# Token and projection stages as one pipeline over uniform tiles, and a quarter of the decay product on VectorE

## The chip, the core and the metric

The kernel runs on one core of a Trainium2 chip. The metric is the device time of one execution in microseconds (us). The engines are PE (TensorE, matrix products; PEld is its weight load), DVE (VectorE), ACT (ScalarE), POOL (GpSimd) and SP (SyncE, which here only issues DMAs). They run side by side, each in the order of its own instructions, and hand over by semaphores.

## The reference

32 images of 38 tokens each (36 patches, two class tokens) pass one layer with 256 channels: patch embedding with layer norm, a recurrent cell, causal attention with rotary positions, and a mixture of 8 experts of which each token takes 2. The parts that the change touches are the first two:

```python
tok = einsum('bnd,de->bne', patches, W) + b            # 768 -> 256
h = layernorm(concat([cls, tok]) + pos_embedding) * gamma + beta
xp = silu(einsum('btd,ed->bte', layernorm(h), W_in))
k, v, q = proj(W_k), proj(W_v), proj(W_q)              # 8 heads x 32
beta = sigmoid(proj(W_beta) + b_beta)
def step(S, inp):                                      # 38 steps, one after the other
    kn = k / (norm(k) + 1e-6)
    delta = v - einsum('bhij,bhj->bhi', S, kn)
    S = tanh(beta[..., None] * S + delta[..., None] * kn[..., None, :])
    Sq = einsum('bhij,bhj->bhi', S, q)
    return S, Sq * silu(Sq)
```

## The kernel before

All 1216 tokens lie in ten tiles of 128 rows (32 images by 4 steps; the last tile has 64 rows). The stages follow each other, with a barrier between two. PSUM has eight banks.

`tokens_stage` (L100) makes the tokens. SP loads six 128x128 blocks of patches per tile (L141, L150), PE multiplies them with `tok_w` (L169), POOL adds positions and bias ahead (L157), DVE adds both (L235) and normalises twice, in batches of 2, 4 and 4 tiles (`GROUPS`), for each batch with a square root on ScalarE (L274). POOL also clears the tables `keys_by_group` and `queries_by_group`, 9728 columns each (L159). PE turns each tile (L178), ScalarE copies it to `zT` (L279), PE multiplies it with W_in in chunks of 512 tokens (L187), and ScalarE's tanh with a DVE multiply make the silu (L286, L264).

`projections_stage` (L317) follows `PLAN`, a list written out by hand that mixes four groups of images for keys and queries ("k") with ten tiles for values and beta ("v"). Keys and queries are products of 304 columns (L395); the sums of squares come from a product with a block matrix (L424), then a square root (L472), a reciprocal (L508) and a product (L511). SP scatters both into their tables (L358). Values and beta are one product of 512 columns per tile (L404). DVE adds the bias (L489), ScalarE takes the tanh of beta and splits the values in three bf16 parts together with DVE and POOL (L443, L450, L502, L455, L531), and SP stores the parts in one DMA (L362) and the beta in four (L366) to memory. DVE's next bias add in the same buffer (ring of 3) waits until these stores have landed.

`scan_stage` (L542) runs the 38 steps. The state lies in two halves `S[a]` of 128x1024. Per step and half PE gets the retrieved values (L681, on top of the values product L675), DVE masks them to delta (L660), PE multiplies delta with the turned keys (L699) into four banks, POOL has meanwhile multiplied beta with the state into `new_state` (L620), DVE subtracts the banks from it in place (L665) and ScalarE's tanh makes the new state (L627). PE also turns the next keys (L708) and multiplies the state with the queries (L689). ScalarE copies that output to one of two buffers (`out`, L640), which SP stores (L580). SP brings beta (1 MB per step, L314) and values (L308) in four steps ahead. Its queue per step is:

```python
ahead(t + AHEAD - 1)   # values, then (after POOL's product) beta
store(t - 2)           # waits for ScalarE's copy
load(t - 3)            # waits until that store has landed, loads it back (L585)
```

ScalarE's `out(t)` waits until the store of step t - 2, which used the same buffer, has landed (L639), and PE's `outs` waits for ScalarE's copy (L687).

## Time and profile before

| | |
|---|---|
| median of 3 runs | 924.72 us (923.55 to 929.36) |
| profiled execution | 924.69 us, of which the span from first to last instruction is 922.9 us |
| granted PE clock, mean | 0.861 |
| PE busy | 673.7 us (73%) |
| DVE busy | 375.9 us (41%) |
| ACT busy | 291.1 us (32%) |
| POOL busy | 325.7 us (35%) |

The granted clock is PE's speed as a share of 2.4 GHz; 0.50 is its lower level, 1.2 GHz. Busy times of different engines overlap. An engine's share over the whole span mixes stages with different limits, so the rows further down are mostly of single stages. "PEq", "POOLq" and "SPq" are the sequencers of the engines; L56 is the barrier between two stages.

### The profile page before, as it was taken

Reading aid. Unit: us, or ns where it says so; the run is one execution under the profiler, and the core shown is the slowest. Engines: PE = TensorE matmul, PEld = TensorE weight load, DVE = VectorE, ACT = ScalarE, POOL = GpSimd, SP = SyncE. Lnnn points to the kernel's source line nnn. Section 1 sums busy time; section 2 is a strip of 40 time slices with the busy share of each in tenths; the row PEclk is TensorE's granted clock in tenths of the full one; section 3 lists DMA queues with packets and bytes.
Section 4 is the critical chain, followed back from the end, with each engine's and each line's share of the span. In section 5 each row is a group of like instructions: output and inputs, shape, how many; then the busy total and the mean of one; then the engine's idle time right before and its main releaser. Section 6 shows DMA issues by size and latency. Waiting matters only on the chain. (4 is left out here: it accounts for less than half of the span.)

```text
span 922.9 us, 15030 instructions
## 1 busy us (share of the span) xinstructions
PE 673.7 (73%) x5388; PEld 444.6 (48%) x5389; DVE 375.9 (41%) x743; ACT 291.1 (32%) x601; POOL 325.7 (35%) x259
## 2 busy tenths in 40 slices
PE   5374866168888888855959888550399999999940
PEld 4353542124444444443737777450267667666730
DVE  3645331526666565544455666352011111111113
ACT  0002532225555555564014544220122222222200
POOL 4500000149999898800365662005200000000026
PEclk9587967559999999977988999755599999999985
DMA  8000111389898988550000000198110011011014
GB/s 330 18 17 0 56 46 53 113 273 284 264 282 268 282 265 258 167 176 0 1 13 2 1 0 0 57 419 372 51 29 28 28 35 33 24 34 34 17 50 129
DMA packets 58337, 104.07 MB, mean 113 GB/s; under 512 B 16880, under 2 KB 46704, under 8 KB 53168
## 3 DMA queue, kind: packets, MB, share of 16 engines
q1 hardware_dynamic: 56432, 98.42, 32.5%
q0 software_dynamic: 1856, 4.98, 1.7%
q8 instruction: 32, 0.52, 0.2%
q14 instruction: 17, 0.14, 0.0%
HBM read 77.27 MB, written 23.63 MB: 109 GB/s over the span
## 5 line engine op out<-in xcount | busy, mean ns | idle before, releaser
L620 POOL TENSOR_TENSOR new_state<-beta,state 128x1024 f32<-128x1024 f32 x76 | 180.4, 2375 | 43.0 <-POOLq L56 21.7
L665 DVE TENSOR_TENSOR new_state<-new_state,ps 128x1024 f32<-128x1024 f32 x76 | 92.8, 1221 | 74.5 <-PE ps L699 73.5
L627 ACT ACTIVATE state<-new_state 128x1024 f32<-128x1024 f32 x76 | 80.3, 1056 | 80.8 <-DVE new_state L665 80.8
L1538 DVE TENSOR_TENSOR hidden<-ps,gate 128x352 f32<-128x352 f32 x52 | 27.3, 525 | 166.4 <-ACT gate L1522 166.4
L1583 POOL DMA_INDIRECT y_rows<-y_slots,slot_hi x10 | 10.0, 999 | 241.0 <-PEq L56 238.2
L1482 PE MATMUL ps<-expert_wd,hiddenT 128*128 (+1 forms) x312 | 76.8, 388 | 1.0 <-ACT hiddenT L1515 1.0
L1469 PE MATMUL ps<-expert_wg,xT_tile 128*128 x208 | 72.2, 471 | 0.6 <-ACT xT_tile L1506 0.6
L1469 PE MATMUL ps<-expert_wu,xT_tile 128*128 x208 | 71.2, 466 | 0.0
L699 PE MATMUL ps<-delta,keys_turned 32*128 32x256 f32 x608 | 56.1, 437 | 16.9 <-DVE delta L660 16.0
L1482 PEld LDWEIGHTS ps<-expert_wd,hiddenT 128*128 128x128 f32 (+1 forms) x312 | 55.2, 190 | 15.4 <-issue 9.9
L689 PE MATMUL ps<-state,queries_by_group 128*32 128x256 f32 x608 | 49.3, 397 | 11.3 <-ACT o_buf L640 10.0
L1522 ACT ACTIVATE gate<-ps 128x352 f32<-128x352 f32 x52 | 24.1, 463 | 91.2 <-PE ps L1469 91.2
L1469 PEld LDWEIGHTS ps<-expert_wu,xT_tile 128*128 128x128 f32 x208 | 40.2, 193 | 22.5 <-issue 1.0
L681 PE MATMUL ps<-state,keys_by_group 128*32 128x256 f32 x608 | 50.9, 408 | 0.0
L699 PEld LDWEIGHTS ps<-delta,keys_turned 32*128 32x128 f32 x608 | 26.2, 188 | 50.4 <-issue 47.6
L1040 POOL TENSOR_TENSOR k_masked<-k_rot,head_mask_t 128x304 f32<-128x304 f32 x64 | 50.2, 814 | 0.0
L1469 PEld LDWEIGHTS ps<-expert_wg,xT_tile 128*128 128x128 f32 x208 | 38.6, 196 | 18.5 <-issue 2.7
L1513 ACT ACTIVATE hiddenT<-ps 128x640 f32<-128x640 f32 x26 | 18.3, 703 | 79.0 <-PE ps L1460 79.0
L708 PE MATMUL ps<-ident,keys_by_group 128*32 128x128 f32 x608 | 27.1, 300 | 19.4 <-PEq L56 19.4
L660 DVE TENSOR_TENSOR delta<-ps,same_head 128x256 f32<-128x256 f32 x76 | 32.0, 421 | 19.7 <-PE ps L681 18.5
L1447 PE MATMUL ps<-ident,x_tile 128*128 128x128 f32 x52 | 10.2, 279 | 38.2 <-DMA x_tile<-x_slots 38.2
L169 PE MATMUL ps<-tok_w,beta 128*128 128x256 f32 x120 | 31.0, 425 | 6.2 <-DMA beta<-in_xT 6.2
(212 smaller groups left out, 1106.8 us busy)
## 6 DMA issues: line engine op xcount, KB each, us to landing
beta<-beta_rows SPq DMA_DIRECT2D x38, 1024.0 KB, 8.6
o_full<-o_buf SPq DMA_DIRECT2D x38, 256.0 KB, 8.2
expert_wd<-in_wd SPq DMA_DIRECT2D x1, 6144.0 KB, 33.2
expert_wg<-in_wg SPq DMA_DIRECT2D x8, 704.0 KB
expert_wu<-in_wu SPq DMA_DIRECT2D x8, 704.0 KB
beta<-in_xT SPq DMA_DIRECT2D x10, 384.0 KB, 5.1
x_slots<-empty_slot SPq DMA_DIRECT2D x1, 3328.0 KB, 11.9
x_tile<-x_slots SPq DMA_DIRECT2D x26, 128.0 KB, 2.0
```

The costliest lines, as they stand in the source:

```text
L169: mm = pe.matmul(ps[:, PROJ + i % 4, 0:E], xt[i % RING][:, c, :], w[:, c, :], start=(c == 0), stop=(c == DC - 1))
L620: pool.tensor_tensor(Tb[a][:], beta[t % AHEAD][:, HALF * W * a:HALF * W * (a + 1)], S[a][:], ALU.mult).then_inc(t_ready[a], 1)
L627: act.activation(S[a][:], Tb[a][:], ACT.Tanh).then_inc(s_ready[a], 1)
L660: dve.tensor_tensor(blocks(D[a][:]), blocks(ps[:, R + a, 0:W]), mask[:].rearrange("q (h i) -> q h i", i=1).broadcast_to([P, NH_CELL, NCELL ...
L665: dve.tensor_tensor(tb, tb, ps[:, U:U + HALF, W * a:W * a + W], ALU.subtract).then_inc(a_ready[a], 1)
L681: mm = pe.matmul(ps[32 * b:32 * b + 32, R + a, 0:W], columns(kbd, t, HALF * a + b), S[a][:, W * b:W * b + W], start=False, stop=True)
L689: mm = pe.matmul(ps[32 * b:32 * b + 32, O, W * a:W * a + W], columns(qbd, t, HALF * a + b), S[a][:, W * b:W * b + W], start=True, stop=True)
L699: mm = pe.matmul(ps[:, U + b, W * a:W * a + W], kts[rows, t % 2, a, :], D[a][rows, :], start=True, stop=True)
L1040: mul = pool.tensor_tensor(km[:, s, c, k], keys.broadcast_to([P, HG, T]), mask.broadcast_to([P, HG, T]), ALU.mult)
L1469: mm = pe.matmul(ps[:, bank + k, 0:HALF], xT[:, s, i * P:(i + 1) * P], w[:, ds(e, 1), i, k * HALF:(k + 1) * HALF].rearrange("q a n -> q (a ...
L1482: mm = pe.matmul(ps[:, Y, 0:E], hT[0:w, 1 - s, j, :], wd[0:w, ds(e, 1), j, :].rearrange("q a n -> q (a n)"), start=(j == 0), stop=(j == FULL))
L1538: dve.tensor_tensor(h[:, s, k * HALF:(k + 1) * HALF], ps[:, U + k, 0:HALF], g[:, s, k * HALF:(k + 1) * HALF], ALU.mult).then_inc(h_ready, 1)
```

## The change

The tokens and projections stages become one `front_stage` over ten equal tiles (the last is filled up with zero rows; the two steps too many go to spare rows in memory). In each iteration every engine works on tiles of different age. Keys and queries are one product of 512 columns per tile with tokens in rows. DVE turns them in blocks of 32x32, and ScalarE writes them into the tables with four copies each, every one with a mask of one group as its scale, so the tables need no clearing and no scatter. The tables' layout is now [step, image, group, head]. Square roots and inverse roots are powers on POOL; silu is one ScalarE function. Values and beta are stored in one DMA each per tile.

In the scan POOL multiplies 768 of the 1024 columns of each half, and DVE the other 256, after delta. The values product is one product over 96 rows for each half instead of four over 12, and the keys are turned by one transpose for each half instead of four products. An output is stored in two DMAs, and loaded back once per tile (four steps) in four DMAs. The beta load waits for DVE's subtraction. The later stages treat the last tile as full: rows without a token get spare slots, and the last tile is written out in two DMAs. One ScalarE copy of three per pair in the attention goes.

The diff, cut to its core (SP, PE, DVE, ACT and POOL of the front, then the scan):

```diff
+            def tile(i):
+                s = i % RING
+                if i >= RING:
+                    sp.wait_ge(xw_done, i - RING + 1)
+                sp.dma_start(x[:, s], d["xT"][i]).then_inc(x_in[s], 16)
+                if i >= RING:
+                    sp.wait_ge(h_ready, i - RING + 1)
+                sp.dma_start(add[:, s], d["t_pos"][i]).then_inc(pos_in[s], 16)
+
+            def store(i):
+                s = i % V
+                tokens = slice(STEPS * i, STEPS * i + STEPS)
+                sp.wait_ge(b_ready, i + 1)
+                sp.dma_start(beta_rows[tokens].rearrange("t i e -> i t e"), vb[:, s]).then_inc(b_out[s], 16)
+                sp.wait_ge(p2_ready, i + 1)
+                sp.dma_start(v_rows[tokens].rearrange("t i a e -> i t (a e)"),
+                             parts[:, s].rearrange("p a e -> p (a e)")).then_inc(v_out[s], 16)
...
+            tokens(0)
+            pe.wait_ge(tab_in, 48)
+            for i in range(1, NT + 2):
+                if i < NT:
+                    tokens(i)
+                if i - 1 < NT:
+                    turn(i - 1)
+                if i == 1:
+                    pe.wait_ge(wi_in, 16)
+                if i == 2:
+                    pe.wait_ge(wp_in, 64)
+                if i >= 2:
+                    keys_queries(i - 2)
+                if i - 1 < NT:
+                    cell_input(i - 1)
+                if i >= 2:
+                    values(i - 2)
...
+            def sums(i):
+                s, k = i % 2, min(i, 1)
+                dve.wait_ge(add_ready, i + 1)
+                dve.wait_ge(xw_done, i + 1)
+                dve.tensor_tensor(h_all[:, i], ps[:, XW + s, 0:E], add[:, i % RING], ALU.add).then_inc(h_ready, 1)
+                dve.wait_ge(h_ready, i + 1)
+                dve.bn_stats(stats[:, s, 0], h_all[:, i]).then_inc(st_ready, 1)
+                dve.wait_ge(st_ready, 2 * i + 1)
+                dve.bn_aggr(mv[:, s, 0], stats[:, s, 0]).then_inc(mv_ready, 1)
+                dve.wait_ge(mv_ready, 2 * i + 1)
+                dve.scalar_tensor_tensor(out=scaled[:, s], in0=h_all[:, i], scalar=mv[:, s, 0, 0:1], in1=gamma[:, k],
+                                         op0=ALU.subtract, op1=ALU.mult).then_inc(g_ready, 1)
...
+                dve.wait_ge(g_ready, i + 1)
+                dve.wait_ge(rs_ready, 2 * i + 1)
+                dve.scalar_tensor_tensor(out=h_all[:, i], in0=scaled[:, s], scalar=rs[:, s, 0:1], in1=shift[:, k],
+                                         op0=ALU.mult, op1=ALU.add).then_inc(h0_ready, 1)
...
+            def keys(i):
+                s = i % 2
+                dve.wait_ge(sq_ready, i + 1)
+                dve.tensor_reduce(ss[:, s], sq[:, s].rearrange("p (h j) -> p h j", h=NH_CELL), AX.X, ALU.add).then_inc(ss_ready, 1)
+                if i >= 2:
+                    dve.wait_ge(q_out, i - 1)
+                dve.transpose(qT[:, s], ps[:, KQ + s, E:]).then_inc(qt_ready, 1)
+                dve.wait_ge(nrm_ready, i + 1)
+                dve.reciprocal(kr[:, s, 1], kr[:, s, 0]).then_inc(rn_ready, 1)
+                dve.wait_ge(rn_ready, i + 1)
+                per_head = kr[:, s, 1].rearrange("p (h a) -> p h a", a=1).broadcast_to([P, NH_CELL, NCELL])
+                dve.tensor_tensor(kn[:, s].rearrange("p (h j) -> p h j", h=NH_CELL),
+                                  ps[:, KQ + s, 0:E].rearrange("p (h j) -> p h j", h=NH_CELL), per_head, ALU.mult
+                                  ).then_inc(kn_ready, 1)
...
+                dve.transpose(kT[:, s], kn[:, s]).then_inc(kt_ready, 1)
...
+            for i in range(NT + 3):
+                if i >= 3:
+                    if i == 3:
+                        dve.wait_ge(wp_in, 64)
+                    biased(i - 3)
+                if i < NT:
+                    sums(i)
+                if i >= 3:
+                    rest0(i - 3)
+                if i < NT:
+                    tokens(i)
+                if 2 <= i < NT + 2:
+                    keys(i - 2)
```

```diff
+            def blocks(i, src, ready, dst, done):
...
+                for n in range(B4):
+                    cp = act.activation(dst[:, STEPS * i:STEPS * i + steps, :, n], tiles, ACT.Copy, scale=own[:, n:n + 1])
...
+            for i in range(NT + 3):
+                if 1 <= i < NT + 1:
+                    copy_out(i - 1)
+                if i >= 3:
+                    part0(i - 3)
+                    decays(i - 3)
+                    blocks(i - 3, kT, kt_ready, kbd, k_out)
+                if 2 <= i < NT + 2:
+                    squares(i - 2)
+                if i >= 3:
+                    part1(i - 3)
+                if 1 <= i < NT + 1:
+                    silu(i - 1)
+                if i < NT:
+                    normalised(i)
...
+                if 2 <= i < NT + 2:
+                    blocks(i - 2, qT, qt_ready, qbd, q_out)
```

```diff
+            def deviation(i, k):
+                s = i % 2
+                pool.wait_ge(mv_ready, 2 * i + k + 1)
+                pool.tensor_scalar(ve[:, s, k:k + 1], mv[:, s, k, 1:2], EPS_LN, None, ALU.add).then_inc(ve_ready, 1)
+                pool.wait_ge(ve_ready, 2 * i + k + 1)
+                pool.tensor_tensor(rs[:, s, k:k + 1], ve[:, s, k:k + 1], power[:, 0, 0:1], ALU.pow).then_inc(rs_ready, 1)
...
+            def norms(i):
+                s = i % 2
+                pool.wait_ge(ss_ready, i + 1)
+                pool.tensor_tensor(root[:, s], ss[:, s], power[:, 1], ALU.pow).then_inc(root_ready, 1)
+                pool.wait_ge(root_ready, i + 1)
+                pool.tensor_scalar(kr[:, s, 0], root[:, s], 1e-6, None, ALU.add).then_inc(nrm_ready, 1)
...
+            for i in range(NT + 3):
+                if i + 1 < NT:
+                    added(i + 1)
+                if i < NT:
+                    deviation(i, 0)
+                    deviation(i, 1)
+                    offset(i)
+                if i >= 3:
+                    decays(i - 3)
+                    part2(i - 3)
+                if 2 <= i < NT + 2:
+                    norms(i - 2)
```

```diff
-                sp.dma_start(o_all[s:rows_in(i):steps_in(i), i].rearrange("p (h e) -> p h e", h=NH_CELL),
-                             same_head(o_full, t)).then_inc(o_in[i], 16)
+                rows = o_full[i].rearrange("(a b) s n e -> a s b n e", a=2)
+                for a in range(2):
+                    sp.dma_start(rows[a, s], obuf[:, t % 2, a]).then_inc(stored[t % 2], 16)
+
+            def load(i):
+                for s in range(2):
+                    sp.wait_ge(stored[s], 32 * len(range(s, STEPS * i + steps_in(i), 2)))
+                for n in range(B4):
+                    sp.dma_start(o_all[NCELL * n:NCELL * n + NCELL, i].rearrange("p (h e) -> p h e", h=NH_CELL),
+                                 same_head(o_full, i, n)).then_inc(o_in[i], 16)
...
                     for a in range(2):
-                        sp.wait_ge(t_ready[a], t + 1 - AHEAD)
+                        sp.wait_ge(a_ready[a], t + 1 - AHEAD)
...
-                if t >= 3:
-                    load(t - 3)
+                if t >= 3 and (t - 3) % STEPS == STEPS - 1:
+                    load((t - 3) // STEPS)
...
-                    pool.tensor_tensor(Tb[a][:], beta[t % AHEAD][:, HALF * W * a:HALF * W * (a + 1)], S[a][:], ALU.mult
-                                       ).then_inc(t_ready[a], 1)
+                    pool.tensor_tensor(Tb[a][:, 0:FRONT], beta[t % AHEAD][:, HALF * W * a:HALF * W * a + FRONT], S[a][:, 0:FRONT],
+                                       ALU.mult).then_inc(t_ready[a], 1)
...
+                    dve.wait_ge(beta_in[t % AHEAD], 16 * (t // AHEAD + 1))
+                    if t >= 1:
+                        dve.wait_ge(s_ready[a], t)
+                    dve.tensor_tensor(Tb[a][:, FRONT:], beta[t % AHEAD][:, HALF * W * a + FRONT:HALF * W * (a + 1)],
+                                      S[a][:, FRONT:], ALU.mult).then_inc(back_ready[a], 1)
+                    dve.wait_ge(back_ready[a], t + 1)
                     dve.wait_ge(u_done[a], t + 1)
                     dve.wait_ge(t_ready[a], t + 1)
...
-                for b in range(HALF):
-                    mm = pe.matmul(ps[32 * b:32 * b + 32, R + a, 0:W], sel[:], vrow[t % AHEAD][:, HALF * a + b, :],
-                                   start=True, stop=False)
+                mm = pe.matmul(ps[:, R + a, 0:W], sel[:, a], vrow[t % AHEAD][:], start=True, stop=False)
...
-                    for b in range(HALF):
-                        mm = pe.matmul(ps[32 * b:32 * b + 32, KT, P * a:P * a + P], columns(kbd, t, HALF * a + b), ident[:],
-                                       start=True, stop=True)
+                    mm = pe.transpose(ps[:, KT, P * a:P * a + P],
+                                      kbd[:, t, HALF * a:HALF * a + HALF].rearrange("q b n h -> q (b n h)"), ident[:])
```

## Rows read from the trace of the kernel before

**Rows 1.** Table of stretches: start:end, length, each engine's busy time, clock, DMA share, GB/s.
```profile
20.00:37.00 17.00, 0.00 (x0) 0.00 (x0) 16.78 (x7) 0.12 (x1) 16.82 (x4) 0.56 0.10 34
37.00:176.00 139.00, 90.39 (x300) 57.03 (x300) 53.46 (x130) 41.81 (x101) 9.01 (x12) 0.78 0.13 39
176.00:192.00 16.00, 0.00 (x0) 0.00 (x0) 3.44 (x2) 0.00 (x0) 0.00 (x0) 0.50 0.68 206
235.00:275.00 40.00, 35.30 (x584) 18.10 (x580) 25.62 (x32) 22.99 (x33) 38.06 (x17) 1.00 0.90 269
402.00:923.00 521.00, 393.29 (x2304) 289.04 (x2304) 175.31 (x441) 136.09 (x345) 112.11 (x154) 0.86 0.19 67
```

**Rows 2.** Order of time, 0 to 37 us: start, length, instructions [idle before, releaser].
```profile
6.16 13.32 PE L169 MATMUL ps<-tok_w,beta 128*128 128x256 f32 x48 [6.16 <-DMA beta<-in_xT]
...
20.23 8.20 POOL L159 MEMSET keys_by_group<- 128x9728 f32 x1
...
21.88 14.96 DVE L227 TENSOR_SCALAR tok_ve<-tok_mv 128x2 f32<-128x2 f32 x1
```

**Rows 3.** Waits, 89 to 192 us: who waited for whom, total, times, longest.
```profile
DVE beta L489 <- DMA beta_rows<-beta: 47.5, 7, 7.4
```

**Rows 4.** Order of time in the scan, 245 to 249 us.
```profile
245.10 1.22 DVE L665 TENSOR_TENSOR new_state<-new_state,ps 128x1024 f32<-128x1024 f32 x1 [0.87 <-PE ps L699]
...
246.35 1.06 ACT L627 ACTIVATE state<-new_state 128x1024 f32<-128x1024 f32 x1 [1.37 <-DVE new_state L665]
246.36 0.42 DVE L660 TENSOR_TENSOR delta<-ps,same_head 128x256 f32<-128x256 f32 x1
...
246.88 0.71 PE L699 MATMUL ps<-delta,keys_turned 32*128 32x256 f32 x8 [0.16 <-DVE delta L660]
...
247.66 1.22 DVE L665 TENSOR_TENSOR new_state<-new_state,ps 128x1024 f32<-128x1024 f32 x1 [0.87 <-PE ps L699]
...
248.79 0.42 DVE L660 TENSOR_TENSOR delta<-ps,same_head 128x256 f32<-128x256 f32 x1
```

**Rows 5.** Instructions on new_state: count, ns min/median/max, first and last start.
```profile
L620 POOL TENSOR_TENSOR new_state<-beta,state x76: 2342/2377/2390, 192.3 to 391.7; 128x1024 f32<-128x1024 f32 x76
```

**Rows 6.** Waits in the scan, all engines and then the SP queue.
```profile
ACT o_buf L640 <- DMA o_full<-o_buf: 11.1, 15, 1.5
...
SPq L585 <- DMA o_full<-o_buf: 79.0, 33, 4.0
```

**Rows 7.** DMA issues, KB each, us to landing; then the loads' issue.
```profile
o_full<-o_buf SPq DMA_DIRECT2D x38, 256.0 KB, 8.2
...
v_rows<-v_parts SPq DMA_DIRECT2D x9, 192.0 KB, 2.3
...
L585 SPq DMA_DIRECT2D xh_all<-o_full x38: 583/601/1189, 215.1 to 400.0; - x38
```

**Rows 8.** Order of time on PE in dense stretches of the front.
```profile
63.61 5.34 PE L169 MATMUL ps<-tok_w,beta 128*128 128x256 f32 x24
68.79 0.60 PE L178 MATMUL ps<-ident,beta 128*128 128x128 f32 x4
...
86.43 1.57 PE L187 MATMUL ps<-zT,W_in_t 128*128 128x192 f32 x8 [0.42 <-ACT zT L279]
...
108.27 3.60 PE L404 MATMUL ps<-W_vb_t,xp2T 128*128 128x512 f32 x8
```

**Rows 9.** Groups of instructions by line and shape: total busy us, mean ns.
```profile
L157 POOL TENSOR_TENSOR tok_pos<-tok_pos,tok_bias 128x256 f32<-128x256 f32 x10 | 7.4, 775 | 12.4 <-DMA tok_bias<-in_t_bias 12.4
...
L443 ACT ACT_TABLE_LOAD x3 | 3.8, 1283 | 0.1
...
L279 ACT ACTIVATE zT<-ps 128x256 f32<-128x256 f32 x9 | 3.3, 380 | 6.9 <-PE ps L178 6.7
...
L798 ACT ACTIVATE xnT<-ps,g_t 128x128 f32<-128x128 f32 x18 | 5.2, 370 | 3.0 <-PE ps L866 2.9
```

**Rows 10.** One line of the attention: ns min/median/max.
```profile
L1174 DVE TENSOR_TENSOR scores<-scores,max x16: 791/793/2891, 479.8 to 571.9; 128x608 f32<-128x608 f32 x16
```

More of the change, by code:

```diff
@@ L146, in _ @@
+            sp.dma_start(wi[:], d["W_in"]).then_inc(wi_in, 16)
+            for t, src in ((wkq, "W_kq"), (wvb, "W_vb"), (bb, "b_beta"), (own, "own_group")):
+                sp.dma_start(t[:], d[src]).then_inc(wp_in, 16)
+            for i in range(2, RING):
+                tile(i)
             for t, src, arrived in later:
                 sp.dma_start(t[:], d[src]).then_inc(arrived, 16)
-            for i in range(RING, NT):
-                sp.wait_ge(proj_done, i - RING + 1)
-                sp.dma_start(xt[i % RING], d["xT"][i]).then_inc(x_in[i % RING], 16)
@@ new lines, in _ @@
+            for k in range(2):
+                sp.dma_start(spare[k], S[k][:]).then_inc(spare_out, 16)
+            sp.wait_ge(spare_out, 32)
+            for i in range(NT):
+                if i + RING < NT:
+                    tile(i + RING)
+                store(i)
+                if i == 1:
+                    sp.wait_ge(v_out[0], 16)
+                    sp.wait_ge(b_out[0], 16)
+                    for t in range(2):
+                        load_values(sp, v_rows, vrow, t, t, row_in)
+                        load_beta(sp, beta_rows, beta, t, t, beta_in)
@@ new lines, in decays, with part2 @@
+            def decays(i):
+                pool.wait_ge(bt_ready, i + 1)
+                pool.tensor_scalar(vb[:, i % V], vb[:, i % V], 0.5, 0.5, ALU.mult, ALU.add).then_inc(b_ready, 1)
+            def part2(i):
+                s = i % V
+                pool.wait_ge(p1_ready, i + 1)
+                pool.tensor_tensor(parts[:, s, 2], rest[:, s], parts[:, s, 1], ALU.subtract).then_inc(p2_ready, 1)
+            for k, exponent in enumerate((-0.5, 0.5)):
+                pool.memset(power[:, k], exponent).then_inc(power_ready, 1)
@@ L1376, in _ @@
             then(dve.tensor_reduce(lo[:], t1[:], AX.X, ALU.max))
-            then(dve.tensor_scalar(lo[:], lo[:], -1.0, float(TILES * P), ALU.mult, ALU.add))
+            then(dve.scalar_tensor_tensor(out=lo[:], in0=lo[:], scalar=-1.0, in1=spare[:, 1], op0=ALU.mult, op1=ALU.add))
             for f, i32, w in ((hi, slot_hi, w_hi), (lo, slot_lo, w_lo)):
@@ L1695, in per_token @@
     def per_token(rows):
-        return tiles(np.broadcast_to(rows, (IMAGES,) + rows.shape)).transpose(1, 0, 2)
+        return tiles(np.broadcast_to(rows, (IMAGES,) + rows.shape))
     z = np.zeros((T, E), np.float32)
```

676 lines of the change are left out of this document (234 added, 442 removed).

## Prediction

> **What bounds the kernel now.** I read the table of stretches first. It cuts the 922.9 us into a front that makes tokens and projections (0 to 192.3), a scan over 38 steps (192.3 to 402) and the rest. The reader should see that the front is poor: from 20 to 37 us PE does nothing while DVE and POOL count as full, from 37 to 176 PE is busy 90.4 of 139 us at a granted clock of 0.78, and from 176 to 192 nothing but DMA goes on. The scan is dense: 35.3 of 40 us of PE at clock 1.00, POOL 38.1, DMA share 0.90 [rows 1].
>
> The order of time explains the first hole. The first product starts at 6.16. At 20.2 POOL begins clearing the key and query tables, 8.2 us each (two of them), and a DVE instruction over two columns that starts at 21.9 lasts 15.0 us, until both are done [rows 2]. The waits explain the middle: DVE's bias add waits 47.5 us for the stores of beta, which share the SP queue with the scatter of keys and queries [rows 3].
>
> In the scan the undisturbed step is a ring of two engines, run once per half of the state. DVE subtracts (1.22), then masks delta (0.42), PE multiplies it with the keys, and the subtraction of the other half starts 0.78 later. From subtraction to subtraction that is 247.66 - 245.10 = 2.56 in the half with the turn of the keys; in the other, delta starts 1.13 after the subtraction instead of 1.26, so it is 2.43. A step is 4.99 [rows 4]. POOL's product takes 2.38 per half, 4.75 per step [rows 5]: just not the bound, with about 0.1 per half to spare. In later steps ScalarE waits for the store of an earlier output, 11.1 us in 15 places, and SP stands 79.0 us behind landings it must see before it goes on [rows 6]; a store takes 8.2 us to land [rows 7].
>
> **The front, part by part.** It becomes one pipeline over ten tiles. Removed: the 16.4 us of clearing (the blocks are now written whole, by masked ScalarE copies), the 32 scatter DMAs, the three batches with their square roots, and three of four beta stores per tile. The product work stays. Per tile on PE, from dense stretches: tokens 12 of 24 records of 5.34, so 2.67; turn 0.60; W_in, eight records of 128 columns at the turn's 0.15, 1.20; keys with queries, four of 512 columns, 3.60/8 x 4 = 1.80; values with beta 1.80 [rows 8]. Sum 8.07.
>
> ScalarE, per tile: seven 256-column instructions at 0.38 are 2.7. Eight masked scattered copies of 256 columns are not shown. Between 0.38 (plain) and 0.74 (twice the 128-column form with a scale) I take 0.48, since 0.37 for 128 columns is mostly fixed [rows 9]. Sum 6.5, below PE. DVE has 14 instructions, none over 0.42 by the nearest rows [rows 4]: at most 5.9.
>
> POOL has three 256-column instructions at 0.78 and seven small ones, three of them powers, of which no row shows the price. From 0.78 at 256 columns and 2.38 at 1024 a column costs 2.1 ns and 0.24 is fixed [rows 5, 9]. A power is thus at least 0.24 and at most, priced as the widest row, 2.38. I take 0.5, nearer the lower end, as it covers one to eight columns. This matters because DVE and POOL hand over four times in one iteration: statistics (1.4), power, second normalisation (0.95), power, then decays and value parts (2 x 0.78), power of the key norms, then reciprocal, product and transpose (1.0). With four other small ones at 0.24 and some 0.4 for handovers this is 6.3 plus three powers: 7.8, just under PE's 8.07. Above 0.6 per power POOL sets the pace, 12 iterations x 3 = 36 us for each us.
>
> SP's queue runs past more now: the patches of tile i+5 go out only behind the value store of tile i, which POOL frees three iterations after that tile's own products. That is over one iteration (8) ahead of need, against a landing of a few us: hidden, but by 5 us only; a POOL that is late makes the patches late next.
>
> Front: 6.2 to the first product, 5 for tile 0's own chain before the pipe is full, 10 x 8.07 = 80.7, 3 for the last tile's silu with nothing beside it, and a drain of 0.4 (bias) + 3.1 (ScalarE, four copies among it) + 1.6 (POOL) + 2.9 (issue 0.6 and landing 2.3 of the value store [rows 7]) + 2 for order = 10. That is 105. PE starts and refills at the low level: the granted clock was 0.56 and 0.50 where it had idled and 1.00 where it was dense [rows 1]; I add 4 for that, and 4 for DVE and POOL blocking each other now and then: 113. The scan starts 79 earlier.
>
> **The scan, part by part.** A quarter of each product goes to DVE, between delta and subtraction. POOL's 768 columns cost 0.24 + 768 x 2.1 ns = 1.84. DVE's 256 columns take 0.42 like delta. They lie in DVE's idle 0.87 before the subtraction, so the ring stays 2.43: delta ends 246.78, the quarter would end 247.20, the subtraction starts 247.66 [rows 4]. If the cover were gone it would cost up to 0.42 x 76 = 32. So the move itself buys almost nothing: the ring of DVE and PE is next behind POOL. PE's part shrinks: the four value products per half become one and the sixteen records of the turn become four (0.60 by [rows 8]). That takes the 0.13 from the longer half: 38 x 0.13 = 4.9 at most; I count 3, since held steps don't profit.
>
> Stores and loads: SP no longer stands behind each landing, but every fourth step it issues four loads at once (2.4 us at 0.6 each [rows 7]), the store is two DMAs, and the beta load now waits for DVE's subtraction, 1.3 later than POOL's product. Behind these queue the next values, beta and store, for which ScalarE waits, and PE behind it. Bounds: -11.1 if all waits go [rows 6], +18 if each of nine bursts delays a store by 2. I take 0. At the end four loads instead of one follow the last store: +2.
>
> **The rest** (521 us [rows 1]) stays: full rows in the last tile, one more output DMA, one small ScalarE copy less per pair, which PE covers. +1.
>
> **Sum.** -79 - 3 + 2 + 1 = -79: span 843.9. The profiled execution was 924.7 for a span of 922.9, and the median of the runs is 924.72, so 1.8 is added: **845.7 us**.
>
> **A row that speaks against the change.** A DVE instruction with both inputs in SBUF took 2891 ns instead of 793 while POOL worked [rows 10]. The quarter is of that kind; delta and the subtraction, each with one input in PSUM, keep to 0.42 and 1.22 beside POOL [rows 4]. In this kernel: the state of a half is ready when its tanh ends, 246.35 + 1.06 = 247.41; POOL runs to 249.25; the same half's delta ends 249.21 [rows 4]. So the quarter waits some 0.04 of its 0.45 slack: nothing in the sum. The Trainium skill says the same (SBUF - State Buffer, Who interferes with whom): such a DVE instruction and a GpSimd one that reads SBUF exclude each other for the whole instruction. The trace agrees by the 2891 ns; by that rule the sum is the same as long as POOL starts first.
>
> **Rivals.**
> - *POOL's powers pace the front.* At 1.2 each the loop is 9.9 instead of 8.07: 12 x 1.8 = +22, 868. For: no row excludes it. Against: they are narrow. 0.20.
> - *Stores hold the scan more.* The bursts add up to 18: about 860. For: DMA share 0.90 already. 0.10.
> - *The scan runs free.* All steps 4.86 and no store waits: 38 x 4.86 + 5 for a slow start = 190 instead of 210: about 828. 0.12.
> - *Slower: the quarter meets POOL in the wrong order.* If the quarter reaches DVE just after POOL begins a product, it waits 1.84, less 0.45 slack, plus the product that this moves: 1.4 x 76 = +106, 952. It decides once the loss per half exceeds 79 / 76 = 1.0. Against: POOL starts at the tanh's end, well ahead. 0.03.
> - My forecast: 0.50, own range 834 to 858.
>
> **Range and chances.** Low 824: the free scan and powers at the lower end. High 885: powers near 1.2 together with the full burst cost. About 1 in 10 lies outside on each side. A measurement can tell about 1% here. Only the slower rival ends above 934; between 915 and 934 only powers near their upper bound (36 x 1.9 = +68). Faster 0.95, same 0.02, slower 0.03.
>
> **What would show it.** After: front ends near 113, one tile each 8.1 us, PE clock near 1 there; no DVE instruction of 15 us. Powers wrong: DVE's waits in the front name POOL. Scan: POOL product 1.84, no POOL wait, step 4.86, DVE's quarter 0.42; stretched quarters would show as a mean far over that. Store waits on ScalarE near 11. I would be wrong if the front's tile time were set by a chain between engines rather than by any one of them.

## The result and the profile after

| | before | changed |
|---|---|---|
| median | 926.74 us (923.55 to 929.36, 4 runs) | 1204.09 us (1197.59 to 1216.77, 4 runs) |
| span of the profiled execution | 922.9 us | 1200.2 us |
| granted PE clock, mean | 0.861 | 0.763 |

The ratio is 1.297, 95% interval 1.289 to 1.306: the change makes the kernel 30% slower. The longest of the four executions of the changed kernel ran in a slower state of the chip and is left out of the ratio. The forecast was 845.7.

Two instructions cut the span into three parts that exist in every version: the first product of state and keys in the scan, and the last product of state and queries. "Front" is the time to the first, "scan" from the first to the second, "rest" what follows. By the lines of before, the first starts at 193.9 and the second at 396.8; the forecast in the same terms is 193.9 - 79 and so on.

| | front | scan | rest | span |
|---|---|---|---|---|
| before | 193.9 | 202.9 | 526.1 | 922.9 |
| forecast | 114.9 | 199.9 | 529.1 | 843.9 |
| changed | 155.0 | 517.4 | 527.8 | 1200.2 |

The scan misses by 317.5 and the front by 40. The rest is as forecast. The table of stretches of the changed kernel (columns as in [rows 1]):

```profile
40.00:80.00 40.00, 12.21 (x46) 6.68 (x45) 8.59 (x23) 13.81 (x29) 7.19 (x12) 0.73 0.33 94
200.00:300.00 100.00, 46.24 (x364) 17.22 (x364) 27.05 (x42) 20.19 (x29) 25.33 (x14) 0.64 0.28 107
690.00:1200.00 510.00, 383.82 (x2279) 281.91 (x2277) 170.75 (x430) 127.67 (x305) 112.28 (x154) 0.87 0.18 65
```

In the scan no engine is busy for long. Before, PE had 35.3 of 40 us and the DMA engines a share of 0.90 at 269 GB/s; now PE has 46 of 100 us, and the share is 0.28 at 107 GB/s. A share of 0.28 is 4.5 of 16 engines on average. The packets in the trace, counted one by one, say it more sharply: between 200 and 300 us exactly four packets of SP's queue are under way for 83% of the time, and five for 10%; before, between 235 and 275 us, it is 16 or 17 for 57%. Who waits, in the scan (165 to 660 us):

```profile
POOL new_state L553 <- ACT state L560: 340.9, 65, 13.7
DVE new_state L604 <- issue: 294.1, 48, 14.4
ACT o_buf L573 <- DMA o_full<-o_buf: 288.2, 33, 18.0
```

At the root is a store that lands late. ScalarE stands 288 us for the landing of an earlier output (11.1 in [rows 6]), and PE's query product, the state, POOL and DVE stand behind ScalarE. The order of time of one step shows that SP is held too, since an issue of values that took 0.5 us before takes 8.8 here:

```profile
310.34 0.55 SPq L95 DMA_DIRECT2D beta<-beta_rows  x1
310.94 1.67 SPq L513 DMA_DIRECT2D o_full<-o_buf  x2
312.64 0.60 ACT L573 ACTIVATE o_buf<-ps 128x512 f32<-128x512 f32 x1 [7.13 <-DMA o_full<-o_buf]
312.71 8.82 SPq L89 DMA_DIRECT2D v_row<-v_rows  x1
```

The compute pieces themselves are as forecast. Instructions of the whole kernel by line: POOL's 768 columns 1.82 us, VectorE's quarter 0.43, the subtraction 1.22.

```profile
L553 POOL TENSOR_TENSOR new_state<-beta,state 128x768 f32<-128x768 f32 x76 | 138.1, 1818 | 379.8 <-ACT state L560 354.1 <-DMA beta<-beta_rows 23.0 <-POOLq L57 2.7
L598 DVE TENSOR_TENSOR new_state<-beta,state 128x256 f32<-128x256 f32 x76 | 32.6, 429 | 13.6 <-DMA beta<-beta_rows 13.6
```

The front shows the same thing once. Its waits from 40 to 95 us, then SP's order of time:

```profile
POOL tok_pos L411 <- DMA tok_pos<-in_t_pos: 37.4, 3, 32.1
ACT tok_z L343 <- POOL tok_nb L423: 32.2, 2, 30.8
PE ps L201 <- DMA tok_x<-in_xT: 28.4, 1, 28.4
```

```profile
50.91 0.67 SPq L95 DMA_DIRECT2D beta<-beta_rows  x1
51.63 0.43 SPq L89 DMA_DIRECT2D v_row<-v_rows  x1
52.10 0.56 SPq L95 DMA_DIRECT2D beta<-beta_rows  x1
52.70 0.76 SPq L145 DMA_DIRECT2D tok_x<-in_xT  x1
53.50 0.87 SPq L148 DMA_DIRECT2D tok_pos<-in_t_pos  x1
```

Two loads of decays for the scan's first steps (1 MB each) go out at 50.9 and 52.1, the next tile's data right behind them, and that tile is missed for 32 us. From one tile to the next it takes 39.3 us there and 10.0 afterwards.

One edit that matters is missing from the diff ahead of the prediction, and the prediction gives it no cost. The tables' new image order turns the load of the decays over:

```diff
-    groups = beta_rows[t].rearrange("(a n) f -> a n f", a=1).broadcast_to([NCELL, B4, B8 * E])
+    groups = beta_rows[t].rearrange("(n b) (a e) -> n a (b e)", n=B4, a=1).broadcast_to([B4, NCELL, B8 * E])
     sp.dma_start(beta[s][:], groups).then_inc(beta_in[s], 16)
```

The 1 MB was 32 copies of four groups, with the copies as the outermost dimension; now it is four groups of 32 copies, with the groups outermost. The store of an output (`"(a b) s n e -> a s b n e"`, one of its two halves `a` per DMA) likewise has four images outermost, where before 128 rows were.

### The profile page after: what moved, and what is told of

Its sections match the earlier page's. It is cut to its first block and busy times, and to the rows that moved or that the text cites. A ratio compares the mean times of both kernels' runs of the same rounds, so it can differ in the third digit from the quotient of the medians.

```text
span 1200.2 us, 13685 instructions
## 1 busy us (share of the span) xinstructions
PE 718.8 (60%) x4580; PEld 433.3 (36%) x4581; DVE 374.3 (31%) x809; ACT 320.7 (27%) x633; POOL 308.6 (26%) x338
## 5 line engine op out<-in xcount | busy, mean ns | idle before, releaser
L553 POOL TENSOR_TENSOR new_state<-beta,state 128x768 f32<-128x768 f32 x76 | 138.1, 1818 | 379.8 <-ACT state L560 354.1
L626 PE MATMUL ps<-state,queries_by_group 128*32 128x256 f32 x608 | 75.2, 584 | 260.5 <-ACT o_buf L573 259.3
L626 PEld LDWEIGHTS ps<-state,queries_by_group 128*32 128x32 f32 x608 | 21.9, 152 | 294.8 <-ACT o_buf L573 275.7
L573 ACT ACTIVATE o_buf<-ps 128x512 f32<-128x512 f32 x38 | 22.6, 596 | 288.9 <-DMA o_full<-o_buf 288.2
L636 PE MATMUL ps<-delta,keys_turned 32*128 32x256 f32 x608 | 82.5, 627 | 7.5 <-DVE delta L593 6.3
L618 PE MATMUL ps<-state,keys_by_group 128*32 128x256 f32 x608 | 65.2, 512 | 0.0
L636 PEld LDWEIGHTS ps<-delta,keys_turned 32*128 32x128 f32 x608 | 36.0, 277 | 64.3 <-issue 64.3
L201 PE MATMUL ps<-tok_w,tok_x 128*128 128x256 f32 x120 | 34.1, 446 | 35.2 <-DMA tok_x<-in_xT 28.4
L201 PEld LDWEIGHTS ps<-tok_w,tok_x 128*128 128x128 f32 x120 | 27.2, 229 | 42.9 <-DMA tok_x<-in_xT 29.4
```

The lines of the kernel that those rows point to most:

```text
L201: mm = pe.matmul(ps[:, XW + i % 2, 0:E], x[:, i % RING, c, :], w[:, c, :], start=(c == 0), stop=(c == DC - 1))
L553: pool.tensor_tensor(Tb[a][:, 0:FRONT], beta[t % AHEAD][:, HALF * W * a:HALF * W * a + FRONT], S[a][:, 0:FRONT], ALU.mult).then_inc(t_read ...
L618: mm = pe.matmul(ps[32 * b:32 * b + 32, R + a, 0:W], columns(kbd, t, HALF * a + b), S[a][:, W * b:W * b + W], start=False, stop=True)
L626: mm = pe.matmul(ps[32 * b:32 * b + 32, O, W * a:W * a + W], columns(qbd, t, HALF * a + b), S[a][:, W * b:W * b + W], start=True, stop=True)
L636: mm = pe.matmul(ps[:, U + b, W * a:W * a + W], kts[rows, t % 2, a, :], D[a][rows, :], start=True, stop=True)
```

## Experiments

In the outcomes, front and scan are the parts defined above, of the profiled execution. They vary between executions: the scans of runs 5 and 6 differ by 5.7 us while their medians agree, so a few us in a part alone tell nothing. A ratio is to the kernel before, executed beside that run. The diffs are cut to the edit in question.

**1 to 4. Is it the outermost four, and of which DMA?** The first spreads the load of the decays over four DMAs with 32 copies outermost (and scales its waits by four):

```diff
-    groups = beta_rows[t].rearrange("(n b) (a e) -> n a (b e)", n=B4, a=1).broadcast_to([B4, NCELL, B8 * E])
-    sp.dma_start(beta[s][:], groups).then_inc(beta_in[s], 16)
+    for n in range(B4):
+        group = beta_rows[t, B8 * n:B8 * n + B8].rearrange("b (a e) -> a (b e)", a=1).broadcast_to([NCELL, B8 * E])
+        sp.dma_start(beta[s][NCELL * n:NCELL * n + NCELL], group).then_inc(beta_in[s], 16)
```

> Only the load of the decays is changed: one DMA for each of the four groups, with the 32 copies as its outermost dimension, in place of one DMA with the four groups outermost. In the changed kernel the DMA share of the scan is 0.28, which is 4.5 of 16 engines, and its step 12.7 us. Theory A (a DMA with four as its outermost dimension runs on four engines, so the 1 MB of decays takes 12 us): DMA share in the scan back to 0.8 or more, step 4.9 to 5.5 us, the hole of 32 us in the front gone; 1204 - 38 x 7.5 - 30 = about 890, at least below 930, unless the five further issues of SP (0.55 us each, seven in a step with the loads of the output) bind at 5 us. Theory B (the new shape of the stores of the scan's output, also with four outermost, is what holds the scan): stays above 1150. Theory C (the quarter on VectorE, or the waits on its product): stays near 1200.

Measured: 934.5 us, ratio to before 1.012 (1.008 to 1.016). Front 133.9, scan 268.7, DMA share 0.80. That is the direction and most of the size of theory A, but not its step of 4.9 to 5.5 us: it is 268.7 / 38 = 7.1.

The second spreads only the store, to a contiguous place (so the later stages read other numbers):

```diff
-                rows = o_full[i].rearrange("(a b) s n e -> a s b n e", a=2)
+                rows = o_full[i].rearrange("b s n e -> (b s n e)").rearrange("(s a p f) -> a s p f", s=STEPS, a=2, p=P)
```

> Only the store of the scan's output is changed: the same two DMAs of 128 KB to a contiguous place with 128 partitions outermost instead of four images. The outputs then lie in other places of the DRAM tensor than the loads expect, so the numbers after it are not the reference's; all sizes and counts are the same. Theory A: the stores bring 256 KB of the 1.25 MB that the four engines carry in a step, so at most a fifth of the step goes: 1110 to 1200. Theory B: the scan goes back to about 210 us, total 880 to 900. Theory C: no change, 1200.

Measured: 1122.3 us, 1.216 (1.204 to 1.227). Scan 439.6.

The third has both.

> Both edits of the two runs beside it (outputs of the scan in other places, as there). Theory A: within 15 us of the first of them, since a store on four engines lands in 3 us or so and ScalarE waits for it two steps later. Theory B: equal to the second. If both shapes count, it is faster than the first by more than 15 us.

Measured: 889.3 us, 0.962 (0.955 to 0.969). Front 136.1, scan 228.9: 45 us faster than the first.

The fourth puts the new order of the decays' load alone into the kernel before:

```diff
-    groups = beta_rows[t].rearrange("(a n) f -> a n f", a=1).broadcast_to([NCELL, B4, B8 * E])
+    groups = beta_rows[t].rearrange("n (a f) -> n a f", a=1).broadcast_to([B4, NCELL, B8 * E])
```

> The kernel before, and only its load of the decays with the four groups as outermost dimension, 32 copies inside. Bytes and buffers are the same, but the groups land on other partitions than the kernel assumes, so its output is not the reference's. Theory A: its scan takes the step of the changed kernel, 12.5 us instead of 5.5, so 925 + 38 x 7 = 1190, range 1150 to 1230, DMA share in the scan near 0.28. Theories B and C: 925 within 10.

Measured: 1177.5 us, 1.276 (1.268 to 1.285). Front 216.2, scan 432.6.

One stretch of the scan of each, the first, third and fourth in this order:

```profile
200.00:300.00 100.00, 73.05 (x740) 28.78 (x744) 55.30 (x84) 42.16 (x58) 50.89 (x28) 0.81 0.80 199
```

```profile
200.00:300.00 100.00, 81.66 (x908) 33.35 (x904) 69.32 (x105) 50.87 (x70) 61.93 (x34) 0.90 1.04 242
```

```profile
200.00:300.00 100.00, 43.30 (x520) 19.54 (x520) 22.58 (x29) 19.73 (x27) 34.95 (x15) 0.65 0.33 119
```

A DMA share over 1 means that the recorded packets overlap a little; I read it as full.

Theory A holds: the order of two dimensions in one load costs 253 us in the old kernel, and its repair gives back 270 in the new one. B and C fall as the main cause. But A's "within 15 us" for the store was too small: with the decays repaired, a store on four engines still costs 268.7 - 228.9 = 40 us of the scan. The count of packets agrees: exactly four are under way for 76% of a stretch of the fourth run's scan (250 to 350 us), and for 13% of the first run's stretch above, where only the store has four outermost. The rates fit as well, though they come from the same stretch and are no second proof: 107 GB/s over 4.5 busy engines is 24 GB/s each; 1 MB of decays and 256 KB of output over four engines are 328 KB each, 13.7 us, and the changed step is 517.4 / 38 = 13.6.

**5 to 7. Both transfers spread with everything in its place, and what the quarter is worth.** The decays are loaded as in the first run; the store goes image by image, 32 rows outermost:

```diff
-                rows = o_full[i].rearrange("(a b) s n e -> a s b n e", a=2)
-                for a in range(2):
-                    sp.dma_start(rows[a, s], obuf[:, t % 2, a]).then_inc(stored[t % 2], 16)
+                rows = o_full[i].rearrange("(a b) s n (h e) -> s b (n h) a e", a=2, h=NH_CELL)
+                for b in range(HALF):
+                    sp.dma_start(rows[s, b], obuf[32 * b:32 * b + 32, t % 2]).then_inc(stored[t % 2], 16)
```

> The decays loaded by group (as in the first run) and the output of a step stored by image: four DMAs of 64 KB, each with 32 partitions outermost, in place of two with four images outermost. Everything lies where the changed kernel has it. Theory A (engines per DMA count, nothing else of the shape): equal to the run with both edits and the contiguous store, 889 us within 12, its scan steps 5.3 to 6.0 us at a DMA share of 0.95 or more. Rival D (SP's issues bind: ten in a step with the loads of the output, 0.45 us each by that run's rows, 4.5 us of a 5.9 us step, plus waits between them): 905 to 950, with SP's waits filling the step.

Measured: 890.9 us, 0.962 (0.957 to 0.968). Front 134.9, scan 223.5. Between 200 and 300 us SP issues for 87 us, and the DMA share is 1.01. This computes all that the kernel before does and is 4% faster than it.

> As the first of this call, but GpSimd takes all 1024 columns of the product of decays and state again, in 2.38 us instead of 1.81. If the ring of GpSimd, VectorE and ScalarE sets the step, each half step gains 0.55 us: 38 x 1.1 = +42 us slower at most. If the transfers set it (DMA share 1.0, 5.9 us per step against 2 x (2.38 + 0.2) = 5.2 for the ring), within 10 us of the first.

Measured: 890.8 us: no difference to 890.9, with the DMA engines as full as there (share 1.03).

> The kernel before with the scan's part of the change alone: GpSimd 768 columns, VectorE 256, the load of the next decays waits for VectorE's subtract. The prediction counts 3 us gained for it, since transfers hold the scan (DMA share 0.85 to 0.94); the rival in which the ring sets the step gives up to 18 us; the rival in which the quarter meets GpSimd in the wrong order gives a loss. Expected 921, range 905 to 928.

Measured: 928.6 us, 1.002 (0.998 to 1.006), so the 3 us that the prediction counted don't show. The quarter on VectorE is worth nothing in either kernel. In the new one the transfers set the step. In the old one POOL was not the bound: from subtraction to subtraction a half takes 2.48 to 2.55 us in dense steps with the quarter, and took 2.43 to 2.55 without it.

**8 to 10. Why does a tile of the front take 9.9 us?** All three start from the fifth run. First, two of four masked key copies on VectorE instead of ScalarE:

```diff
+                for n in range(2):
+                    dve.tensor_scalar(kbd[:, STEPS * i:STEPS * i + steps, :, n], tiles, own[:, n:n + 1], None, ALU.mult)
```

> As the first of this call, and in the front two of the four masked copies of the keys are made by VectorE. In the runs so far a tile of the front takes 9.9 us, of which ScalarE is busy 8.2, 5.3 of it in eight masked copies of 0.66. Theory F1 (ScalarE paces the front): 1.3 us less per tile over some 10 tiles, 10 to 14 us faster than the first of this call. Theory F2 (the powers on GpSimd with the hops to and from VectorE pace it, 1.65 + 0.6 + 0.6 us per tile): no gain, or a loss of up to 10 us, since VectorE gets 1 us more in the same loop.

Measured: 897.3 us, 6 slower than 890.9; tile 10.2. F1, with its 10 to 14 us gained, falls. (The "8.2 busy" is a sum of durations of instructions that overlap; the time in which ScalarE is busy is 7.4 to 7.5 us a tile.)

Then only the order of a round (POOL's part of the edit; ScalarE's squares and VectorE's sums of squares move ahead in the same way):

```diff
                 if i < NT:
                     deviation(i, 0)
+                if 2 <= i < NT + 2:
+                    norms(i - 2)
+                if i < NT:
                     deviation(i, 1)
```

> The version with both loads and stores mended, and in the front only the order of the work of a round: ScalarE makes the squares of the keys first, VectorE sums them before it waits for the tokens' power, and GpSimd takes the power of the sums (1.66 us) between the two powers of the tokens instead of last. Theory F2 (VectorE and GpSimd in a ring: 6.3 us of work and hops, 2.8 of powers, 1.3 of GpSimd's other work between them make the 9.9 us of a tile): the ring loses the 1.66 us and the 1.1 us of the decays and third parts that lie before it, and ScalarE with 8.2 us busy is next: tile 8.2 to 9.0, seven full tiles and three short ones, 8 to 14 us faster than 891. Theory F1 (ScalarE already paces it): no change.

Measured: 886.8 us, 0.957 (0.953 to 0.961), not distinguishable from 890.9; a full tile grew to 10.5, which neither theory allows.

> As the run beside it, and two of the four masked copies of the keys on VectorE, which alone made the tile 0.3 us longer. With theory F2 ScalarE is the bound once the powers are early, so the copies now pay: tile 7.6 to 8.4, 2 to 8 us faster than the run beside it. If VectorE with GpSimd is still the ring, it is 3 us slower than that run.

Measured: 889.1 us, tile 10.5: not to be told from the ninth run. GpSimd's order of time in the ninth run names what neither theory had:

```profile
88.34 0.73 POOL L417 TENSOR_TENSOR tok_pos<-tok_pos,tok_bias 128x256 f32<-128x256 f32 x1 [4.52 <-DMA tok_pos<-in_t_pos]
```

POOL waits 4.5 us for positions. Its last instruction of the round before ended at 83.8, SP issued the store that waits for it at 83.85 and the load of the positions behind that store, at 85.07. With the powers early, this closes a ring through SP.

**11. Are narrow loads the rest of the scan?**

> The mended version with its decays loaded by one DMA, 32 copies outermost and four groups inside, so that each of the 16 engines writes eight neighbouring partitions and all engines together write all 128, while in the mended version every one of the four DMAs writes 32 partitions. The groups land on other partitions than the state has, so the output is not the reference's; bytes and rows are the same. The mended version moves 245 GB/s in the scan at a DMA share of 1.0, the kernel before 270 at 0.9. Theory P (the narrow destinations slow the transfers): about 270 GB/s again, step from 5.75 to 5.0 or 5.2 us, 865 to 870. Rival Q (it is not the load's shape but something else of the scan, such as four stores in place of one or the extra loads of outputs): within 8 us of 891.

Measured: 859.6 us, 0.930 (0.927 to 0.932). Rival Q falls. Scan 201.6, as before the change (202.9):

```profile
200.00:300.00 100.00, 83.67 (x1030) 34.86 (x1026) 80.42 (x120) 57.00 (x78) 72.37 (x40) 1.00 0.89 273
```

This wide load puts the groups on other partitions than the state has, so it prices a load and is no repair.

**12 to 15. SP's order, the early decays, the powers, two queues.** The twelfth, on the fifth run's kernel:

```diff
-            for i in range(NT):
-                if i + RING < NT:
-                    tile(i + RING)
-                store(i)
+            for r in range(NT + 2):
+                if r + RING < NT:
+                    tile(r + RING)
+                i = r - 2
+                if i >= 0:
+                    store(i)
```

> The version with loads and stores mended (890.9 us), and in the front SP issues the load of tile i + 4 ahead of the store of tile i - 2 instead of that of tile i, so two rounds earlier. In the runs so far GpSimd waits 2.5 to 2.9 us per tile (4.5 with the powers early) for the positions of the next tile, whose load SP issues just behind the store that waits for GpSimd's last third part. Theory R (SP's order closes the front's ring: GpSimd's last part, SP's issues of 0.54 + 0.59 + 0.45 us, landing, GpSimd's add): tile 9.9 to 8.2..9.0, 7 to 12 us faster than 890.9. Theory F2 alone (GpSimd's powers with VectorE are a ring of 9.9 of themselves, and the wait for the positions is only the slack in it): within 4 us.

Measured: 878.2 us, 0.948 (0.943 to 0.954). Front 134.9 to 122.9. GpSimd no longer waits for positions, but the tile is 9.28, not the 8.2 to 9.0 of theory R. The size came out for another reason: in the fifth run one tile, whose loads stand behind those of the first two steps' decays, takes 19.9 us, and here it takes 9.28 like the others. That is 10.6 of the 12 us. SP's ring itself was worth about 0.5 us a tile.

> As the run beside it, and the loads of the first two steps' decays (2 MB) come after the store of tile 4, when all tiles are loaded, instead of after that of tile 1. The tile during which they run took 19.9 us instead of 9.9 in the mended version (39.3 in the changed kernel). With tile loads queued behind them: 8 to 11 us faster than the run beside it. If the earlier tile loads hide this already, within 3 us of it.

Measured: 876.6 us; front 121.0. The early tile loads had hidden the loads of decays already.

> As the run beside it (tiles first, decays late), and the powers early: squares, their sums and the 1.66 us power ahead in ScalarE's, VectorE's and GpSimd's order. Alone the order gained 4 us and made the tile 10.4, with 4.5 us of waiting for positions. If that wait was SP's order (theory R), GpSimd's ring now shortens by the 2.7 us of powers and parts, and ScalarE (8.2 us busy per tile) is next: tile 8.2 to 8.6, 5 to 12 us faster than the run beside it. If not, within 3 us.

Measured: 867.5 us, 0.937 (0.931 to 0.942). Front 112.7, tile 8.34. The stretch from 60 to 90 us, then three starts out of one tile:

```profile
60.00:90.00 30.00, 25.75 (x102) 15.68 (x102) 17.84 (x51) 26.67 (x56) 19.96 (x34) 1.00 0.50 123
```

```profile
61.11 0.42 DVE L325 TENSOR_TENSOR v_rest<-ps,v_parts 128x256 f32<-128x256 f32 x1 [1.66 <-ACT v_parts L384]
...
61.94 1.82 POOL L436 TENSOR_TENSOR k_root<-k_ss,exponents 128x8 f32<-128x8 f32 x1 [1.75 <-DVE k_ss L294]
...
65.45 0.60 ACT L351 ACTIVATE tok_z<-h_all,tok_nb,tok_rs 128x256 f32<-128x256 f32 x1 [0.94 <-POOL tok_nb L431]
```

No single engine sets the pace. Over three whole tiles (57.83 to 82.84 us) PE is busy 7.6 us a tile and ScalarE 7.4. ScalarE stands 0.94 us a tile for GpSimd, GpSimd 1.75 for VectorE, and VectorE 1.66 for ScalarE: a ring of three engines, whose longest part is ScalarE's four masked copies of the queries (2.65 us).

The order of the powers, which gained 4 us in the ninth run (within the spread of its executions), gains 9 us here, once SP's order is changed: with the powers early a tile takes 10.5 us behind SP's old order and 8.34 with the new one. This kernel computes all that the one before does and is 6.3% faster.

> As the third of this call, and in the scan ScalarE issues the loads of groups 2 and 3, SP those of 0 and 1, so that two queues write 64 partitions at a time. Theory P (a DMA that writes 32 partitions is slowed by its destination: 245 GB/s against 273 with all 128): part of the 31 us that the wide but wrong load gained comes back, GB/s 255 to 270, 10 to 25 us faster than the third, less 38 x 0.1 to 0.5 us if ScalarE's two issues of 0.45 us delay its tanh. If only the number of DMAs counts: same or slower by up to 19 us.

Measured: 867.0 us, 0.935 (0.929 to 0.941): no difference that can be told from 867.5. The rate is 238 GB/s between 200 and 300 us (243 in the fourteenth run), so theory P's 10 to 25 us did not come with two queues. Whether ScalarE's issues ate part of a gain, no run separates.

**16. Partitions or number of DMAs?**

```diff
-        sp.dma_start(beta[s][NCELL * n:NCELL * n + NCELL], group).then_inc(beta_in[s], 16)
+        sp.dma_start(beta[s][n::B4], group).then_inc(beta_in[s], 16)
```

> The version with loads and stores mended (890.9 us), its four loads of a step's decays unchanged in number, bytes and row length, but each writes 32 partitions four apart instead of 32 neighbouring ones. The groups then lie on other partitions than the state has, so the output is not the reference's. Theory P (the transfers are slowed because a load writes only a block of 32 neighbouring partitions): the rate of the single wide load comes back, near 270 GB/s and 860 to 866 us. Rival N (it is the number of DMAs, four for one): 885 to 893, DMA share 1.0 at 245 GB/s.

Measured: 882.3 us, 0.955 (0.949 to 0.961), between the fifth run (890.9) and the eleventh (859.6), and outside what either theory said. Scan 217.9. Its stretch of the scan, then its DMA issues of the decays in that stretch (KB each, us to landing), then those of the fifth run:

```profile
200.00:300.00 100.00, 77.55 (x871) 31.93 (x867) 67.28 (x102) 49.15 (x68) 61.77 (x35) 0.91 0.82 243
```

```profile
beta<-beta_rows SPq DMA_DIRECT2D x70, 256.0 KB, 3.5
```

```profile
beta<-beta_rows SPq DMA_DIRECT2D x72, 256.0 KB, 5.6
```

P is right about the DMA engines. Loads that write partitions four apart land in 3.5 us instead of 5.6 and occupy the engines 0.82 instead of 1.01, for nearly the same rate (243 and 248 GB/s). A packet of 8 KB, one row of the decays, takes 0.54 us on average in the fifth run, 0.43 here and 0.42 with the single wide load, so the number of DMAs costs the engines nothing that shows. But then SP is next: its issues fill 95 of 100 us, at 0.63 us for a load to strided partitions (0.46 to neighbouring ones). How the 31 us between the fifth and the eleventh run divide between partitions and issues stays open.

## Why the prediction was wrong, step by step

- **"Stores and loads ... I take 0", with bounds -11.1 and +18. This step failed**, by some 317 us. It counted issues and waits of the transfers, and took what each transfer costs from [rows 7] as if its shape were unchanged. The load of the decays was priced by its wait alone. The store's split in two was seen, its outermost dimension wasn't. Runs 1, 3 and 4 show the mechanism in its place: with four outermost the DMA share falls from 0.90 to 0.28 (0.33 in the old kernel with that edit alone), four packets are under way at a time, and a step takes 13.6 us instead of 5.3. The load of the decays accounts for 270 us of the kernel's time, the store for 45 more once the load is spread.
- The Trainium skill states the rule (DMA: Bandwidth & Descriptors, Why a DMA increments its semaphore by 16 and not by 1): a DMA runs on the largest number of engines, at most 16, that divides the slowest dimension of both access patterns; and its rules for kernel authors warn of an outermost dimension smaller than 16, such as a broadcast. By that rule both transfers run on four engines; the trace agrees, with four packets under way for 83% of the time and 4.5 engines busy on average. This rule spoke against the change and should have been a rival. Its price could have been worked out from [rows 1]: 269 GB/s over 0.90 x 16 engines is 18.7 GB/s each, so 328 KB on each of four take 17.5 us a step and the kernel about 114.9 + 38 x 17.5 + 529 = 1309 us. The few busy engines turned out faster, at 24 GB/s, so this estimate is 105 us too high.
- **Front, 113: 155.0.** Of the 40 us, 20 go with the repairs of load and store (155.0 to 134.9), nearly all of it at the one tile behind the early loads of decays (39.3 us, then 19.9). Another 12 go with SP's order, 10.6 of them at the same tile. "Hidden, but by 5 us only" looked at the store ahead of the next tile's loads and failed on what it did not look at: 2 MB of decays stand ahead of one of them. GpSimd's wait of 2.5 to 2.9 us for the positions of the other tiles was mostly slack. The 0.5 us per power was 0.57 for two of them and 1.65 for the key norms:

```profile
L418 POOL TENSOR_TENSOR tok_rs<-tok_ve,exponents x20: 556/567/587, 13.6 to 126.3; 128x1 f32<-128x1 f32 x20
...
L428 POOL TENSOR_TENSOR k_root<-k_ss,exponents x10: 1652/1654/1683, 30.5 to 144.3; 128x8 f32<-128x8 f32 x10
```

  The forecast's own loop of 6.3 us plus three powers gives 6.3 + 2.8 = 9.1, and in the twelfth run the tile is 9.28, with VectorE waiting up to 3.5 us a tile for the power of the key norms. So the loop was right and its price wrong: the rival "POOL's powers pace the front" was the true one there. The masked copy, taken at 0.48, is 0.73 by itself and 0.66 in a row of four, which overlap:

```profile
L368 ACT ACTIVATE keys_by_group<-k_turned,own_group x40: 497/737/756, 34.6 to 149.6; 128x256 f32<-128x256 f32 x36, 128x128 f32<-128x128 f32 x4
```

  So ScalarE is busy 7.4 us a tile instead of 6.5, and PE 7.6 instead of 8.07; neither was the bound. The forecast said it would be wrong if a chain between engines set the tile time; it did. With three orders changed, the front is 112.7 against the 114.9 forecast, but that is another kernel with another bound, and no support for the forecast's sum.
- **Quarter.** "The move itself buys almost nothing" was right: 1.82 and 0.43 against 1.84 and 0.42, and runs 6 and 7 show no gain. Its mean over the runs with both transfers spread is 0.52 to 0.56, still within the idle time before the subtraction. The slower rival, the wrong order with POOL, did not come about.
- **Scan length.** The dense ring was 2.48 per half in the third run, forecast 2.43: the longer half came down from 2.55 to 2.48, but the shorter one went up from 2.43 to 2.48, so of the 3 us counted only 38 x 0.02, under 1 us, was there. In the fourteenth run the scan still takes 229.9 against 199.9. Its DMA engines are full (share 1.04), with four loads a step that write 32 neighbouring partitions each. With one wide load the scan was 201.6.
- **Rest.** +1.7 against +3: right. The table switch didn't happen: the front has two table loads, at 0.75 and 18.89 us, and no more.
- **The chances.** "Slower" had 0.03, all on one unlikely mechanism. Every edit of a transfer's pattern was treated as free, so the slow side had no candidate for what happened.

## What to carry over

When a layout changes, read every DMA on both of its sides again, and look first at the outermost dimension: in this kernel four there instead of 32 was worth 253 us. A DMA share that had fallen to a third while every engine stood behind DMAs was the mark of it. And in a queue that issues in order, a load that is needed soon belongs ahead of a store that waits for the consumer, and ahead of large loads that are needed late (10.6 us at one tile here). A second fault can hide what a repair is worth (4 us and then 9 for the same reordering), so repaired parts should be tried again together.

## What the runs showed of the hardware

- With four as the outermost dimension of the load of the decays and of the store, exactly four packets were under way for 83% of the time and 4.5 of 16 engines were busy on average, at 24 GB/s per busy engine. Small DMAs behind them in SP's queue were held too: the 48 KB of values landed 14.9 us after their issue (median, 200 to 300 us), and even the issue instruction took 8.8 us in the step shown, instead of 0.5.
- A power on GpSimd took 0.57 us for one column and 1.65 for eight: 0.155 us per further column, about 74 times the 2.1 ns of a multiply.
- Four loads of 32 neighbouring partitions kept the DMA engines full (1.01) for 248 GB/s; one load over all 128 moved 273 at 0.89. The same 8 KB packet took 0.54 us in the first case, 0.42 in the second, and 0.43 when 32 partitions four apart were written.
